# A decoder layer whose token mix is folded into two scaled copies of each feed-forward weight

### What does this kernel compute?

```python
# three stages, each: x = layernorm(x + stage(x)); x is 32 x 256 x 256, 16 heads of 16, M = 120 context rows
x = layernorm(x + causal_low_rank_attention(x))
x = layernorm(x + cross_attention(x, ctx_1024))
x = layernorm(x + ffn(x))

def ffn(x, W_r, W_k, W_v, mu_r, mu_k):
    x_prev = concatenate([zeros((B, 1, C)), x[:, :-1, :]], axis=1)
    xr = mu_r * x + (1.0 - mu_r) * x_prev
    xk = mu_k * x + (1.0 - mu_k) * x_prev
    r = sigmoid(xr @ W_r)
    k_act = square(relu(xk @ W_k))
    return r * (k_act @ W_v)
```

### Which lines change?

The products kf and rf are taken from the turned x2 and from the same tile one token to the left, with two weights each: mu W for the present token and (1 - mu) W for the one before. The four scaled weights are made at the start, their high parts on ScalarE (`mixed`), their low parts on VectorE. The turned x2 is split into high and low (`xxc`, `x2lo`), and `delta`, `mixk`, `mixr` and the splits of the mixed copies are gone. kf and rf have 24 matmuls each where they had 12. The PE order is unchanged.

```diff
 ACT_ORDER = """
-    xhi0 qhi0 khi0 xhi1 xhi2 khi1 qhi1 ...
+    xhi0 qhi0 khi0 mixed0.5 mixed0.6 mixed0.7 mixed0.8 xhi1 xhi2 khi1 qhi1 ...
 DVE_ORDER = """
-    ... weight0.4 weight0.5 wxc0 ... neg0.1 weight0.6 qlo2 ... delta0 neg3 mixk0 max3.5 mixr0 res1 xklo0 ...
+    ... weight0.5 weight0.6 weight0.7 wxc0 ... neg0.1 weight0.8 weight0.4 qlo2 ... x2lo0 neg3 max3.5 res1 ...
-    ... stat2 delta3 mixk3 norm2.2 xklo3 mixr3 xrlo3 ksq3 klow3 gate3 sum3 stat3 norm3.2
+    ... stat2 x2lo3 norm2.2 ksq3 klow3 gate3 sum3 stat3 norm3.2
-        SPLIT = ("Wq", "Wk", "Wv", "Wo", "Wr", "Wkf", "Wvf")
+        SPLIT = ("Wq", "Wk", "Wv", "Wo", "Wvf", "Wr", "Wrp", "Wkf", "Wkfp")
-                "vx": a_["vx_ready"], "xx": a_["x2T_ready"], "kf": a_["k_relu_done"], "rf": a_["r_tanh_done"],
+                "vx": a_["vx_ready"], "xx": v_["x2T_lo"], "kf": a_["k_relu_done"], "rf": a_["r_tanh_done"],
+            def two_rows(w):
+                return [(ww, ss, k, now) for now, name in ((1, w), (0, w + "p")) for k in range(KC)
+                        for ww, ss in split_terms(name, x2T)]
             def kf(n, part):
...
-                pe.wait_ge(g_["xk_lo"], n + 1)
-                rows_out_split(bank, "Wkf", xk).then_inc(filled["f_kf"], 1)
+                pe.wait_ge(v_["x2T_lo"], n + 1)
+                terms = two_rows("Wkf")
+                for a in range(KC):
+                    for e, (ww, ss, k, now) in enumerate(terms):
+                        last = nc.tensor.matmul(bank[:, a * T:(a + 1) * T], ww[:, k, a * P:(a + 1) * P],
+                                                ss[:, k, now:now + T], start=(e == 0), stop=(e == len(terms) - 1))
+                last.then_inc(filled["f_kf"], 1)
             def rf(n, part):
...
-                pe.wait_ge(g_["xr_lo"], n + 1)
-                tokens_out_split(bank, xr, "Wr").then_inc(filled["f_rf"], 1)
+                pe.wait_ge(v_["x2T_lo"], n + 1)
+                terms = two_rows("Wr")
+                for j in range(NT):
+                    for e, (ww, ss, k, now) in enumerate(terms):
+                        last = nc.tensor.matmul(bank[:, j * C:(j + 1) * C], ss[:, k, now + j * P:now + (j + 1) * P],
+                                                ww[:, k, :], start=(e == 0), stop=(e == len(terms) - 1))
+                last.then_inc(filled["f_rf"], 1)
+            def mixed(n, i):
...
+                for a in range(KC):
+                    last = nc.scalar.activation(w_hi[name][:, a, :], raw[whole][:, a, :], ACT.Copy, scale=mu[:, a:a + 1])
+                last.then_inc(a_["mixed_hi"], 1)
-            def mix(dst, mu, ready):
-                for kc in range(KC):
-                    last = nc.vector.scalar_tensor_tensor(dst[:, kc, :], dx[:, kc, :], cols[:, mu, kc:kc + 1],
-                                                          x2T[:, kc, 0:T], op0=ALU.mult, op1=ALU.add)
-                last.then_inc(v_[ready], 1)
+            def x2lo(n, part):
+                dve.wait_ge(a_["x2T_hi"], n + 1)
+                nc.vector.tensor_tensor(x2T[1][:, :, 1:1 + T], bank_of("xx", n)[:].rearrange("p (a b) -> p a b", a=KC),
+                                        x2T[0][:, :, 1:1 + T].bitcast(F32), ALU.subtract).then_inc(v_["x2T_lo"], 1)
```

More of the change, by code:

```diff
@@ L44 @@
 ACT_ORDER = """
[L45 to L49, removed]
+    xhi0 qhi0 khi0 mixed0.5 mixed0.6 mixed0.7 mixed0.8 xhi1 xhi2 khi1 qhi1 khi2 vpad0 vpad1 qhi2 xhi3 exp0 vxc0 exp0.3
@@ L50 @@
+    exp0.2 khi3 exp0.5 qhi3 exp0.4 vpad2 exp0.1 exp1 vxc1 yhi0 exp1.3 vpad3 exp1.2 exp1.4 xtc0 kxc0 exp1.5 aexp0 kxc1
+    exp1.1 gc0 exp2.2 exp2.5 yhi1 vxc2 xxc0 exp2.3 kxc2 exp2 exp2.1 exp2.4 xtc1 relu0 sq0 exp3.2 aexp1 tanh0 gc1 yhi2
+    exp3 exp3.3 xxc1 exp3.1 kxc3 exp3.4 xtc2 vxc3 exp3.5 aexp2 relu1 sq1 gc2 tanh1 yhi3 xxc2 xtc3 aexp3 relu2 gc3 sq2
+    tanh2 xxc3 relu3 sq3 tanh3
 """
 DVE_ORDER = """
-    lsrc0 folded0 weight0.1 biasc0 qlo0 klo0 weight0.2 weight0.3 zero0 klo1 qlo1 weight0.4 weight0.5 wxc0 max0.2
@@ L53 @@
[L53 to L57, removed]
@@ L58 @@
-    smax3 anrm3 stat1 ksq2 norm1.2 klow2 ress3 gate2 sum2 norm3.1 stat2 delta3 mixk3 norm2.2 xklo3 mixr3 xrlo3 ksq3
-    klow3 gate3 sum3 stat3 norm3.2
+    lsrc0 folded0 weight0.1 mu0 biasc0 qlo0 klo0 weight0.2 weight0.3 zero0 klo1 qlo1 weight0.5 weight0.6 weight0.7
+    wxc0 max0.2 bvrep0 max0 max0.3 neg0 klo2 max0.1 max0.5 cc0 max0.4 neg0.1 weight0.8 weight0.4 qlo2 max1.3 max1.2
+    max1 klo3 qlo3 neg1 max1.1 out0 max1.5 max1.4 max2.2 out0.1 neg1.1 pbc0 max2.1 max2 res0 max2.3 norm0 out1 max2.5
@@ L60 @@
+    smax0 max2.4 anrm0 neg2 neg2.1 max3.3 max3.1 ress0 max3 norm0.1 out1.1 max3.2 x2lo0 neg3 max3.5 res1 norm1 out2
+    smax1 still0 max3.4 ksq0 anrm1 klow0 neg3.1 out2.1 gate0 ress1 sum0 norm1.1 res2 x2lo1 norm2 stat0 smax2 out3
+    anrm2 ksq1 norm0.2 klow1 out3.1 ress2 gate1 sum1 norm2.1 res3 x2lo2 norm3 smax3 anrm3 stat1 ksq2 norm1.2 klow2
+    ress3 gate2 sum2 norm3.1 stat2 x2lo3 norm2.2 ksq3 klow3 gate3 sum3 stat3 norm3.2
 """
 POOL_ORDER = """
-    xlo0 rows0 xlo1 rows1 consts0 xlo2 rows2 xlo3 resc0 ylo0 dev0 resc1 xp0 dev0.1 ylo1 dev1 xp1 resc2 xrlo0 ylo2
@@ L63 @@
-    dev1.1 dev2 xrlo1 xp2 dev0.2 resc3 ylo3 dev2.1 dev3 xrlo2 xp3 dev1.2 dev3.1 dev2.2 dev3.2
+    xlo0 rows0 xlo1 rows1 consts0 xlo2 rows2 xlo3 resc0 ylo0 dev0 resc1 xp0 dev0.1 ylo1 dev1 xp1 resc2 ylo2 dev1.1
+    dev2 xp2 dev0.2 resc3 ylo3 dev2.1 dev3 xp3 dev1.2 dev3.1 dev2.2 dev3.2
 """
@@ L138, in decoder_layer @@
         pause = sb("pause", [P, 1])
-        SPLIT = ("Wq", "Wk", "Wv", "Wo", "Wr", "Wkf", "Wvf")
+        SPLIT = ("Wq", "Wk", "Wv", "Wo", "Wvf", "Wr", "Wrp", "Wkf", "Wkfp")
+        MIXED = {"Wr": ("Wr", 0), "Wrp": ("Wr", 1), "Wkf": ("Wkf", 0), "Wkfp": ("Wkf", 1)}
         w_hi = {n: sb("hi_" + n, [P, KC, C], F32R) for n in SPLIT}
@@ L147, in decoder_layer @@
         cols = sb("cols", [P, 5, KC])
+        mu_cols = sb("mu_cols", [P, 2, 2, KC])
         BQ, BK, BV, MUR, MUK = range(5)
@@ L203, in decoder_layer @@
         x2 = sb("x2", [P, NT, C])
[L204 to L208, removed]
+        x2T = [sb("x2T_" + part, [P, KC, 1 + T], F32R) for part in ("hi", "lo")]
         k_relu = sb("k_relu", [P, KC, T])
@@ L213, in decoder_layer @@
         gated = r_tanh
-        xk_f32 = r_tanh[:].rearrange("p a b -> p (a b)").rearrange("p (a b) -> p a b", a=KC)
         parts_dram = [nc.dram_tensor(f"parts_dram{r}", [2, DH, 3, 2, PAIRS // KC, KC * T], F32, kind="Internal").ap()
@@ L233, in decoder_layer @@
         a_ = sems("xT_hi", "q_hi", "k_hi", "v_ready", "yT_hi", "x1T_ready", "a_exp_done", "g_ready", "vx_ready",
-                  "x2T_ready", "k_relu_done", "r_tanh_done", "xk_hi", "xr_hi", "k_act_hi", "kxT_ready")
+                  "x2T_hi", "k_relu_done", "r_tanh_done", "k_act_hi", "kxT_ready", "mixed_hi")
         x1_ready, x2_ready = sem("x1_ready"), sem("x2_ready")
@@ L244, in decoder_layer @@
         v_ = sems("q_lo", "k_lo", "shift_hi", "shift_lo", "shift_turned", "s2_max_done", "s2_rec_done", "a_ready",
-                  "sum1_done", "sum2_done", "gated_done", "xr_ready", "xk_ready", "k_squared", "k_act_lo")
+                  "sum1_done", "sum2_done", "gated_done", "x2T_lo", "mu_ready", "k_squared", "k_act_lo")
         bn_done = [sem(f"bn_done{i}") for i in range(3)]
@@ L249, in decoder_layer @@
         rstd_done = [sem(f"rstd_done{i}") for i in range(3)]
-        g_ = sems("xT_lo", "yT_lo", "x_c_ready", "x1p_ready", "dx_done", "xk_lo", "xr_lo", "sum3_done")
+        g_ = sems("xT_lo", "yT_lo", "x_c_ready", "x1p_ready", "sum3_done")
         x_loaded = [sem(f"x_loaded{r}") for r in range(2)]
@@ L297, in weight_place, with mixed_place @@
             return [SPLIT[i] for stage, _, i in steps_of(DVE_ORDER) if stage == "weight"].index(name) + 1
+        def mixed_place(name):
+            return [SPLIT[i] for stage, _, i in steps_of(ACT_ORDER) if stage == "mixed"].index(name) + 1
         block = es.enter_context(nc.Block())
@@ L649, in kf @@
                 if n == 0:
-                    pe.wait_ge(w_ready, weight_place("Wkf"))
-                pe.wait_ge(g_["xk_lo"], n + 1)
-                rows_out_split(bank, "Wkf", xk).then_inc(filled["f_kf"], 1)
+                    pe.wait_ge(w_ready, max(weight_place("Wkf"), weight_place("Wkfp")))
+                pe.wait_ge(v_["x2T_lo"], n + 1)
[5 more added lines that the diff above has]
+                last.then_inc(filled["f_kf"], 1)
             def rf(n, part):
@@ L656, in rf @@
                 if n == 0:
-                    pe.wait_ge(w_ready, weight_place("Wr"))
-                pe.wait_ge(g_["xr_lo"], n + 1)
-                tokens_out_split(bank, xr, "Wr").then_inc(filled["f_rf"], 1)
+                    pe.wait_ge(w_ready, max(weight_place("Wr"), weight_place("Wrp")))
+                pe.wait_ge(v_["x2T_lo"], n + 1)
[5 more added lines that the diff above has]
+                last.then_inc(filled["f_rf"], 1)
             def vf(n, part):
@@ L726, in exp @@
                         elif name in SPLIT:
```

(45 more changed lines are left out.)

### What does the profiler show before the change?

How to read it: one execution, slowest core, us unless ns; L and a number is a source line. 1 busy time by engine, 2 the same in 40 slices (tenths; PEclk the granted TensorE clock), 3 DMA queues, 4 the chain that set the end, 5 groups by cost and what they waited for, 6 DMA issues and landing times.

```text
span 187.8 us, 3550 instructions; the slowest of 8 cores (181.8 to 187.8 us)
## 1 busy us (share of the span) xinstructions
PE 150.5 (80%) x1300; PEld 118.5 (63%) x1300; DVE 126.5 (67%) x287; ACT 62.0 (33%) x113; POOL 41.2 (22%) x51
## 2 busy tenths in 40 slices
PE   2655713987999979949996999899999876798970
PEld 2555813875877755638784568688776764686860
DVE  1503905384373697606899869899899998789762
ACT  2014103002135541240552066663587212431510
POOL 0050860000001020020113111271328142522001
PEclk9999685585599995696998599999999999999995
DMA  5699934996896779693671000200010100010101
GB/s 123 177 288 253 336 119 106 203 233 214 162 163 191 222 162 324 156 175 46 122 131 30 10 0 5 63 3 7 3 56 5 56 2 0 0 59 0 56 2 56
DMA packets 14378, 20.29 MB, mean 108 GB/s; under 512 B 3642, under 2 KB 9658, under 8 KB 14331
## 3 DMA queue, kind: packets, MB, share of 16 engines
q1 hardware_dynamic: 14169, 19.57, 42.1%
q0 software_dynamic: 192, 0.49, 1.1%
HBM read 12.59 MB, written 7.47 MB: 107 GB/s over the span
## 4 chain that ended last, share of the span: by engine, by line
PE 35%; issue 25%; DMA 12%; POOL 10%; DVE 9%; SPq 5%; ACT 2%; POOLq 1%; DVEq 0%; ACTq 0%
PE ps_wide L531 8%; PE ps_m L497 7%; DMA parts_dram<-parts 6%; POOL rstd L1144 4%; PE ps_o L577 4%; SPq L337 3%; DMA x_in<-in_x_turned 3%; PE ps_wide L544 3%; PE ps_m L488 3%; DVE row_max L956 3%; DMA shift_dram<-shift_turned 2%; PE ps_m L449 2%; POOL x_res L827 1%; PE ps_m L610 1%; POOL sum L853 1%
## 5 line engine op out<-in xcount | busy, mean ns | idle before, releaser
L956 DVE TENSOR_REDUCE row_max<-ps_wide 128x4 f32<-128x1024 f32 (+1 forms) x24 | 28.7, 1212 | 11.5 <-PE ps_wide L544 11.3
L732 ACT ACTIVATE p<-ps_wide 128x1024 f32<-128x1024 f32 x24 | 24.3, 1027 | 31.8 <-PE ps_wide L544 31.8
L531 PE MATMUL ps_wide<-stack 53*128 53x128 f32 (+3 forms) x256 | 29.3, 331 | 5.7 <-issue 3.8
L531 PEld LDWEIGHTS ps_wide<-stack 51*128 51x128 f32 (+1 forms) x256 | 20.0, 206 | 14.8 <-issue 8.9
L1144 POOL TENSOR_TENSOR rstd<-var,neg_half 128x2 f32<-128x2 f32 x12 | 10.5, 875 | 46.5 <-DVE var L1011 46.4
L815 POOL TENSOR_TENSOR xT_lo<-x_in,xT_hi 128x512 fp32r<-128x512 f32 x4 | 5.0, 1260 | 44.5 <-ACT xT_hi L687 44.5
L577 PE MATMUL ps_o<-p,v_pad 128*32 128x256 f32 (+1 forms) x256 | 14.6, 378 | 0.0
L673 PE MATMUL ps_m<-idle 128*128 128x256 bf16 x80 | 10.5, 274 | 1.1 <-DVE r_tanh L1094 0.7
L577 PEld LDWEIGHTS ps_o<-p,v_pad 128*32 128x32 f32 x256 | 8.1, 124 | 4.9 <-issue 2.1
L821 POOL TENSOR_TENSOR yT_lo<-y32T,yT_hi 128x512 fp32r<-128x512 f32 x4 | 5.1, 1273 | 27.0 <-ACT yT_hi L738 27.0
L695 ACT ACTIVATE parts<-ps_m,cols 128x256 fp32r<-128x256 f32 x8 | 3.4, 470 | 21.0 <-DMA parts_dram<-parts 19.4
(11 more groups left out here) (152 smaller groups left out, 383.1 us busy)
## 6 DMA issues: line engine op xcount, KB each, us to landing
parts_dram<-parts SPq DMA_DIRECT2D x24, 256.0 KB, 5.5
stack<-parts_dram SPq DMA_DIRECT2D x16, 384.0 KB, 7.4
x_in<-in_x_turned SPq DMA_DIRECT2D x4, 256.0 KB, 7.6
p<-in_weights SPq DMA_DIRECT2D x2, 512.0 KB, 11.5
x_res<-in_x SPq DMA_DIRECT2D x4, 256.0 KB, 3.9
out_x<-sum SPq DMA_DIRECT2D x8, 128.0 KB, 1.9
p<-in_weights SPq DMA_DIRECT2D x1, 768.0 KB, 8.9
p<-in_weights SPq DMA_DIRECT2D x2, 256.0 KB, 4.2
```

What stands on the lines that cost most here:

```text
L531: nc.tensor.matmul(target[:, at_h:at_h + width], stack[slot_of(n)][r0:r0 + rows_n, left, h // 2, rows_at:rows_at + P], stack[slot_of(n)][r ...
L732: nc.scalar.activation(p[:, c, :], wide_of("T", n, c)[:], ACT.Exp).then_inc(exp_done[c], 1)
L956: nc.vector.tensor_reduce(row_max[:, half, :, j0:j0 + nj, tile], wide_of("S", n, c)[:].rearrange("p (g j w) -> p g j w", j=nj, g=2), AX_X, ...
```

### How long did it take before?

| | before |
|---|---|
| time, median of 3 runs | 188.6 us (187.94 to 189.54) |
| span of the profiled execution, slowest core | 187.8 us (cores from 181.8 us) |
| PE busy (TensorE matmuls) | 150.5 us, 80%, 1300 matmuls |
| DVE busy (VectorE) | 126.5 us, 67% |
| ACT busy (ScalarE) | 62.0 us, 33% |
| POOL busy (GpSimd) | 41.2 us, 22% |
| chain that ended last | PE 35%, issue 25%, DMA 12%, POOL 10%, DVE 9% |

### What happened to the run time?

The edit cost 4.9% of the run time.

| | before | after |
|---|---|---|
| time, median of 5 runs | 188.6 us (187.9 to 191.9) | 199.3 us (196.6 to 199.5) |
| ratio to before | | 1.0487 (95% interval 1.0424 to 1.0550) |
| spans of the cores in the profiled execution | 181.8 to 187.8 us | 189.3 to 194.7 us |
| PE busy, slowest core | 150.5 us, 1300 matmuls | 160.4 us, 1396 matmuls |
| DVE busy, slowest core | 126.5 us | 113.2 us |

The ratio, times 188.6 us, is 197.8 us: 9.2 us slower (8.0 to 10.4). The mean span of a core, over all cores of all executions, is 184.5 us for the kernel before (14 executions, those beside the experiments) and 192.6 us for the changed one (5): 8.1 us more.

What follows compares the result with a forecast made beforehand. TensorE has almost no room from 121 to 154 us, then sequence 3's chain of waits bounds the kernel. Added: 2.7 + 1.4 + 3.5 = 7.6 us, giving 196.2 us, range 192.0 to 199.5 us.

Steps and rivals of the forecast that it cites:

- The price of a matmul: In kf and rf: eleven starts take 1.18 us, so a matmul costs 0.118 us and each step grows by 1.4 us.
- Up to xx2: Stretch up to 154 us: four steps add 5.6 us, TensorE has 2.9 us unused, so 2.7 us remain.
- even if all of it fills: Up to 154 us: the added matmuls may fill all of TensorE's 2.9 us unused, leaving 2.7 us.
- VectorE's relief buys no more than TensorE's idle time there: Up to 154 us: VectorE's relief cannot bring the added time below the 2.7 us that remain.
- The strongest way to the other side: To 154 us VectorE sets the pace; relief of 2.4 us a sequence gives about 7 us, 188 us total; no separate chance.
- rf2 goes straight on: Ahead of sequence 3's zz3: rf2's 1.4 us are added in full, as zz3 starts with no idle time before it.
- kf2 mostly falls into TensorE's wait ahead of g3: Before g3: kf2's added 1.4 us are mostly taken by g3's wait of 1.07 us.
- The end: kf3 and rf3 add 1.4 us each in series, and 28 warm matmuls start 0.7 us later: 3.5 us.
- The start is worth nothing: At the kernel's start: scaling the weights falls into ScalarE's waits for DMA and is given nothing.

### Why was the prediction right, and which terms were off?

The main cause of the measured slowdown is the 96 matmuls that kf and rf gained, on an engine that had little room for them. The stretches below are bounded by the starts of TensorE's turns of x1 (steps xt) and x2 (steps xx), in the order xx0, xt1, xx1, xt2, xx2, xt3, xx3, where the digit is the sequence; kf0 and rf0 lie between xt1 and xx1, kf1 and rf1 between xt2 and xx2, kf2 and rf2 between xt3 and xx3, and kf3 and rf3 behind xx3. From xx0 to the end, the kernel before takes 76.5 us; with nothing but those matmuls added it takes 84.6 us; the changed kernel takes 84.8 us; and the changed kernel with 12 matmuls a step instead of 24 takes 74.3 us. One such matmul costs 0.118 us, so 96 are 11.3 us. Added to the kernel before they cost 8.1 us, as idle time of TensorE took in the rest; taken out of the changed kernel, which has little idle time left there, they give back 10.5 us. Against the kernel before, the relief of the other engines gives back 2.2 us of the 10.5, so the change ends 8.3 us slower from that point, inside the 9.2 us (8.0 to 10.4) of the whole run.

The forecast was 196.2 us, from 192.0 to 199.5 us, with 0.90 on slower by over 1%. By the ratio the kernel takes 197.8 us. Term by term:

- **The price of a matmul, 0.118 us at full clock**, held: the stretch from xt1 to xx1 is 2.82 us longer with 24 matmuls a step than with 12 (16.78 against 13.96 us), which is 24 times 0.118. The Trainium skill, TensorE: Matmul & The Clock Gate, section "Back-to-back issue gap", has N/2.4 + 2.5 ns for an isolated matmul on the warm clock; worked out for 256 columns that is an estimate of 109 ns. The matmuls of the trace stand in a row with a weight load each, and their 118 ns, a little more, decide.
- **Up to xx2, four steps of 1.4 us less all of TensorE's idle time, 2.7 us**: measured 3.2 us (43.25 to 46.44 us from xx0 to xx2), and two misses of opposite sign make that up, which is luck. The step that fell short is "even if all of it fills": from xt1 to xx2 TensorE idled for 3.3 us before and still for 1.6 us after, so that stretch grew by 4.0 us. A term that the sum lacked, VectorE's relief ahead of xt1, gave 0.8 us back.
- **VectorE's relief buys no more than TensorE's idle time there** held in the changed kernel, but the prediction took for one stretch what was two. Between xt1 and xx1 TensorE already set the pace before, busy for 13.48 of 13.88 us: with VectorE relieved and 12 matmuls kept, the stretch took 13.96 us against 13.89. Between xt2 and xx2 VectorE set it: 15.43 us fell to 13.83 with VectorE relieved, and the added matmuls then raised it to 16.67. So 1.6 us of relief existed there and was used up under the matmuls.
- **The strongest way to the other side, 7 us of relief that pays for the matmuls**, was wrong: with no matmul added, all relief together is 2.8 us up to xx3, of which the wait of the warm matmuls takes 0.6 us back at the end. It was not for want of relief. The prediction took 2.4 us of VectorE's work off each sequence, 9.6 us in all; from xx0 on VectorE's busy time fell by 12.4 us. The work taken away, less x2lo, had been busy for 10.6 us, and three instructions that had run beside work of GpSimd got 2.7 us shorter: two scalings of a_nrm, 1.31 and 0.98 us before and 0.28 us each now, and one product for the attention's y, 1.44 us before and 0.43 us now.
- **rf2 goes straight on, 1.4 us, and kf2 mostly falls into TensorE's wait ahead of g3**, the product of sequence 3's cross-attention before rf2, held: the time from g3 to zz3, the product behind rf2, grew by 1.44 us, and on the five cores at full clock xt3 to g3 did not grow, 5.32 us before and 5.14 after. The stretch from xx2 to xx3 grew by 1.2 us on those five; on the other three a fall of the clock, which the prediction did not have, added 1.2 to 1.5 us more.
- **The end, 3.5 us, with kf3 no earlier because of the warm matmuls** held: 3.44 us measured. kf3 starts 0.7 us later after xx3 (5.04 against 4.35 us), kf3 to rf3 is 1.42 us longer and rf3 to vf3 1.48 us, and what follows is 0.2 us shorter. With 28 of the warm matmuls taken out of the changed kernel, kf3 started right after x2lo, the clock stayed at full speed over kf3, rf3 and vf3, and the end fell from 19.95 to 17.06 us; the whole kernel took 193.0 to 194.8 us, still slower than before.
- **The start is worth nothing** held: with ScalarE's scaling steps removed and plain weights used, the kernel still took 196.0 and 198.5 us, and xx0, by which the start is over, begins at 107.7 us there, at 106.9 us in the changed kernel and at 109.1 us in the kernel before (means of eight cores).

The sum, forecast and measured: 2.7 and 3.2, 1.4 and 1.7 (the mean with the clock's fall), 3.5 and 3.4; together 7.6 and 8.3 us. The rest up to 9.2 us is not assigned. It is within the interval of the ratio, and it does not show in the mean over all cores of all executions, 184.5 us before and 192.6 us after, which is 8.1 us more; the time of a run is that of its slowest core, and the cores of one execution differ by up to 6 us before this stage begins.

### What carries over to other kernels?

Folding an elementwise mix into weights trades VectorE time for TensorE time. Price it where it acts: here VectorE lost 13 us of work, which without the added matmuls brought 2.8 us up to the last stretch, while those matmuls, 11.3 us of them, cost the changed kernel 10.5 us. Then look at what stands between the new, shorter way and its goal: fixed filler work in the order of an in-order engine, timed for the old way, can hide the gain (2.9 us here, found by taking 28 filler matmuls out) or, if it waits on a bank that the change frees later, open an idle gap that it was there to close.

### What did the runs show that was not expected?

- After xx2, TensorE's turn of x2 of sequence 2, TensorE idled for 1.26 us between filler matmuls, where before it had idled for 0.19 us. In the five kernels with that gap the granted clock then fell from 1.00 to 0.50, which is the 1.2 GHz level, on 15 of 40 cores, and in the three with 0.28 us or less on none of 24; ahead of the gap lay 0.6 us of filler, the four transposes and another 0.9 us of idle time. Twelve filler matmuls then took 2.3 to 2.7 us instead of 1.48, and xt3 came about 0.8 to 1.2 us late. With most of the waiting filler moved into the gap none of eight cores showed it, where 15 of 40 would give three. The Trainium skill, TensorE: Matmul & The Clock Gate, section "What's actually happening", has the throttled clock as the default that activity releases, with 1.2 and 2.4 GHz as the two levels. The trace agrees in that on core 0 the clock was at 0.50 from 155 to 158 us, with TensorE busy throughout, and back at 1.00 from 159 us on. What decides which cores fall is open.
- With 28 of the filler matmuls ahead of kf3 taken out, TensorE idled 1.06 us there, and there the clock fell on none of the eight cores: from xx3, the turn of x2 of sequence 3, to the end took 17.0 to 17.1 us. So the length of one idle gap alone does not settle it.
- The filler matmuls cost time even at full clock: those between xx2 and xt3, the next turn of x1, held xt3 up by 0.38 us on each core of the changed kernel (3.70 us from xx2 to xt3 with the clock at full speed, 3.32 us with nine of the waiting twelve moved ahead of the gap).
- VectorE's scaling of a_nrm took 1.31 and 0.98 us where an addition of GpSimd ran beside it, and 0.27 to 0.28 us where none did; in the changed kernel, where GpSimd no longer splits the mixed copy, its later additions did not meet it.
